# First routing in groups of sequences during attention, one row region per expert

### What is the reference?

```python
x = L0_attn_x                                   # (16, 256, 128)
x = x + attention(layernorm(x))                 # 8 heads of 64, causal softmax
x = x + moe(layernorm(x))                       # 8 experts, F = 512
x = x + linear_attention(layernorm(x))          # 16 heads of 8
x = x + capacity_moe(layernorm(x))              # 8 experts, F = 256

def moe(x):                                     # each token goes to one expert
    logits = x @ Wr + br
    idx = argmax(logits, -1); gate = softmax(logits, -1)[idx]
    return gate * (gelu(x @ W1[idx] + b1[idx]) @ W2[idx] + b2[idx])
```

### What does the change do?

The first routing is done in six groups of sequences, of 4, 4, 2, 2, 2 and 2. Each is routed inside the attention pipeline: a group's logits, argmax and flags in the step of its last logits, its ranks on TensorE one sequence later, and its places, rows and slots two sequences later. Running row counters (`next_row`) are carried from group to group. Each expert has a region of 4096 rows in `sorted0`, so a row's place doesn't depend on later groups. GpSimd scatters one tile after each pair of heads, from the step after a group's slots on. At the end VectorE works out which expert each of the 39 tiles belongs to and the row at which it starts, and SyncE loads each tile from a row read into a register. The pad fill covers all regions and is written by ten transfers in place of 78. The attention loops are unrolled in the program for all engines. The 16 filler matmuls ahead of each expert stage are gone.

```diff
+GROUPS = ((0, 4), (4, 4), (8, 2), (10, 2), (12, 2), (14, 2))
+LAG = 4
...
-    sorted0 = nc.dram_tensor("sorted0", (MAXT * P, ROW), fp32, kind="Internal").ap()
+    sorted0 = nc.dram_tensor("sorted0", (E * NTOK + MAXT * P, ROW), fp32, kind="Internal").ap()
...
+        RANK = T + TB * E
+        def rank_bank(g):
+            return Mb if sum(GROUPS[g]) + LAG <= B else Ob
+        group_at = {b0 + n - 1 + LAG: g for g, (b0, n) in enumerate(GROUPS)}
...
-            for dst in (sorted0, sorted1):
-                with sp.Fori(0, MAXT) as t:
-                    sp.dma_start(dst[bass.ts(t, P), :], pad[:, :]).then_inc(padded, 16)
+            for e in range(E + 1):
+                n = NT if e < E else MAXT
+                region = sorted0[e * NTOK:e * NTOK + n * P, :].rearrange("(t p) c -> p t c", p=P)
+                sp.dma_start(region, bc(pad[:, None, :], [P, n, ROW])).then_inc(padded, 16)
+            sp.dma_start(sorted1.rearrange("(t p) c -> p t c", p=P), bc(pad[:, None, :], [P, MAXT, ROW])).then_inc(padded, 16)
...
+                if r == 0:
+                    sp.wait_ge(rows_known, 1)
                 def load_rows(k, n, turn):
+                    if r == 0:
+                        row = sp.value_load(rows0[0:1, bass.ds(k, 1)], min_val=0, max_val=E * NTOK + (MAXT - 1) * P)
+                        tile = src[bass.ds(row, P), :]
+                    else:
+                        tile = src[bass.ts(k, P), :]
                     wait(sp, rs("y_out", r), k - RING + 1)
-                    sp.dma_start(xr[:, n, :], src[bass.ts(k, P), :]).then_inc(row_in[r][n], 16)
+                    sp.dma_start(xr[:, n, :], tile).then_inc(row_in[r][n], 16)
...
-            steady(pool, 4, 4, B + 2, attention)
-
-            pool.wait_ge(padded, 16 * 2 * MAXT)
-            for r, dst in ((0, sorted0), (1, sorted1)):
-                pool.wait_ge(rs("slot_ready", r), 1)
-                for t in range(NT):
-                    if t == NT - 4:
-                        pool.sem_inc(few_left[r], 1)
-                    pool.indirect_dma_start(dst, bass.IndirectOffsetOnAxis(ap=slots[:, t:t + 1].bitcast(u32), axis=0),
-                                            xt[:, t, :], None).then_inc(rs("scattered", r), 16)
+                    if (b, j) in scatter_at:
+                        g, t = scatter_at[b, j]
+                        if g == 0 and t == 0:
+                            pool.wait_ge(padded, 16 * (E + 2))
+                        pool.wait_ge(rs("slot_ready", 0), g + 1)
+                        scatter(0, sorted0, t)
+            def scatter(r, dst, t):
+                pool.indirect_dma_start(dst, bass.IndirectOffsetOnAxis(ap=slots[:, t:t + 1].bitcast(u32), axis=0),
+                                        xt[:, t, :], None).then_inc(rs("scattered", r), 16)
+            scatter_at = {}
+            for g, (b0, n) in enumerate(GROUPS):
+                for k in range(TB * n):
+                    slot = NPAIR * (b0 + n + 5) + 3 + k
+                    scatter_at[slot // NPAIR, slot % NPAIR] = (g, TB * b0 + k)
+            for b in range(B + 8):
+                attention(b, b % 2, b // 2)
+            for r in range(2):
+                if r == 1:
+                    pool.wait_ge(rs("slot_ready", 1), 1)
+                    for t in range(NT):
+                        scatter(1, sorted1, t)
...
+                    if j == 3 and b - 1 in group_at:
+                        group_ranks(group_at[b - 1])
...
-            steady(pe, 4, 5, B + 3, attention)
+            def group_ranks(g):
+                wait(pe, rs("oh_ready", 0), g + 1)
+                n = E * TB * GROUPS[g][1]
+                flags = ohb[:, :, :].rearrange("p e t -> p (e t)")[:, 0:n]
+                pe.matmul(rank_bank(g)[:, RANK:RANK + n], before_b, flags, start=True, stop=True)
+                pe.matmul(rank_bank(g)[:, RANK + n:RANK + 2 * n], ones_b, flags, start=True, stop=True).then_inc(rs("rank_ps", 0), 1)
+            for b in range(B + 5):
+                attention(b, b % 2, b // 2)
...
-            def keep_busy(r):
-
-                pe.wait_ge(few_left[r], 1)
-                for _ in range(16):
-                    pe.matmul(bank[7][:, :], cb[:, IDENT:IDENT + P], cb[:, 0:512], start=True, stop=True)
-
-            ranks(0, 1)
-            keep_busy(0)
...
-            keep_busy(1)
...
+                    if j == 3 and b in group_at:
+                        group_softmax(group_at[b])
...
+            def group_softmax(g):
+                n = TB * GROUPS[g][1]
+                act.wait_ge(rs("exp_in", 0), g + 1)
+                act.activation(few(rc, n, g % 2), few(rb, n), ACT.Exp).then_inc(rs("exp_out", 0), 1)
+            for b in range(B + 4):
+                attention(b, b % 2, b // 2)
...
-            softmax(0)
...
+                    if j == 0 and b - 2 in group_at:
+                        group_places(group_at[b - 2])
...
+                    if j in (1, 2) and b - 2 in group_at:
+                        (group_rows, group_slots)[j - 1](group_at[b - 2])
+                    if j >= 1 and b in group_at:
+                        (group_logits, group_argmax, group_flags)[j - 1](group_at[b])
...
+            def tiles_of(g):
+                b0, n = GROUPS[g]
+                return TB * b0, TB * n
+            def group_logits(g):
+                t0, n = tiles_of(g)
+                if g == 0:
+                    dve.wait_ge(loaded_w, 16 * 9)
+                logit, top = few(lg, n), tm[:, 0:n]
+                ps = by_token[:, E * t0:E * (t0 + n)].rearrange("p (t e) -> p e t", e=E)
+                link(dve.tensor_tensor(logit, ps, bc(br_sb[:, :, None], [P, E, n]), ALU.add))
+                link(dve.tensor_reduce(top, logit.rearrange("p e t -> p t e"), AX.X, ALU.max))
+                dve.tensor_tensor(few(rb, n), logit, bc(top[:, None, :], [P, E, n]), ALU.subtract).then_inc(rs("exp_in", 0), 1)
+            def group_argmax(g):
+                t0, n = tiles_of(g)
+                hit = few(ra, n)
+                link(dve.tensor_tensor(hit, few(lg, n), bc(tm[:, None, 0:n], [P, E, n]), ALU.is_equal))
+                link(dve.tensor_tensor(hit, hit, bc(ewt[:, :, None], [P, E, n]), ALU.mult))
+                link(dve.tensor_reduce(tn[:, 0:n], hit.rearrange("p e t -> p t e"), AX.X, ALU.max))
+            def group_flags(g):
+                t0, n = tiles_of(g)
+                link(dve.tensor_tensor(few(oh, n), few(ra, n), bc(tn[:, None, 0:n], [P, E, n]), ALU.is_equal))
+                dve.tensor_copy(few(ohb, n), few(oh, n)).then_inc(rs("oh_ready", 0), 1)
+            def group_places(g):
+                t0, n = tiles_of(g)
+                dve.wait_ge(rs("rank_ps", 0), g + 1)
+                flat = "p e t -> p (e t)"
+                rank = rank_bank(g)[:, RANK:RANK + E * n].rearrange("p (e t) -> p e t", e=E)
+                tot = rank_bank(g)[:, RANK + E * n:RANK + 2 * E * n]
+                link(dve.tensor_tensor_scan(few(rb, n, 1).rearrange(flat), after[n // TB][:, :, :].rearrange(flat), tot, 0.0,
+                                            ALU.mult, ALU.add))
+                link(dve.tensor_tensor(few(rd, n), few(rb, n, 1), tot.rearrange("p (e t) -> p e t", e=E), ALU.subtract))
+                link(dve.tensor_tensor(few(rd, n), few(rd, n), rank, ALU.add))
+            def group_rows(g):
+                t0, n = tiles_of(g)
+                link(dve.tensor_tensor(few(rd, n), few(rd, n), bc(next_row[:, :, None], [P, E, n]), ALU.add))
+                link(dve.tensor_tensor(next_row[:, :], next_row[:, :], few(rb, n, 1)[:, :, n - 1], ALU.add))
+                link(dve.tensor_tensor(few(rd, n), few(rd, n), few(oh, n), ALU.mult))
+            def group_slots(g):
+                t0, n = tiles_of(g)
+                link(dve.tensor_reduce(tn[:, 0:n], few(rd, n).rearrange("p e t -> p t e"), AX.X, ALU.add))
+                dve.tensor_copy(slots[:, t0:t0 + n], tn[:, 0:n])
+                dve.wait_ge(rs("exp_out", 0), g + 1)
+                link(dve.tensor_reduce(tm[:, 16:16 + n], few(rc, n, g % 2).rearrange("p e t -> p t e"), AX.X, ALU.add))
+                dve.reciprocal(xt[:, t0:t0 + n, GATE], tm[:, 16:16 + n]).then_inc(rs("slot_ready", 0), 1)
+            for b in range(B + 6):
+                attention(b, b % 2, b // 2)
...
+            def row_of_tile():
+                link(dve.tensor_scalar(skipped[:, :], padc[:, :], -1.0, float(NTOK), ALU.mult, ALU.add))
+                link(dve.tensor_tensor(tcmp[:, :, :], tcmp[:, :, :], bc(skipped[:, None, :], [P, MAXT, E]), ALU.mult))
+                link(dve.tensor_reduce(rowf[:, :], tcmp[:, :, :], AX.X, ALU.add))
+                link(dve.tensor_tensor(rowf[:, :], rowf[:, :], k128[:, :], ALU.add))
+                dve.tensor_copy(rows0[:, :], rowf[:, :]).then_inc(rows_known, 1)
...
-            dve.wait_ge(loaded_w, 16 * 9)
-            logits(0)
-            first_equal(lg[:, :, :])
-            dve.wait_ge(rs("exp_out", 0), 1)
```

(56 more changed lines are left out.)

### What did one profiled run look like?

One profiled execution on the slowest core, in us unless ns is written; L12 is line 12 of the kernel. 1 busy time (PEld: TensorE's weight loads), 2 busy tenths in 40 slices (PEclk: granted clock), 3 DMA queues, 4 the chain that ended last, 5 costly groups with the idle time before them and its releaser, 6 DMA issues.

```text
span 797.8 us, 15931 instructions
## 1 busy us (share of the span) xinstructions
PE 580.9 (73%) x3745; PEld 429.4 (54%) x3747; DVE 503.5 (63%) x1815; ACT 402.9 (51%) x1476; POOL 383.8 (48%) x556
## 2 busy tenths in 40 slices
PE   4999999999999997021999749999997301033992
PEld 2677777777777765010999714455554200013872
DVE  3675566666666654501788549999999477402871
ACT  1677777667777774100676525677775300001550
POOL 1463444433443444275355446777776100474774
PEclk9999999999999999555999959999999555555996
DMA  9823100000000000012122140000000000011330
GB/s 330 295 83 85 33 2 0 0 0 0 0 0 0 0 2 1 14 54 61 52 68 67 36 105 0 2 2 0 0 0 0 0 0 1 24 54 54 100 100 17
DMA packets 37102, 32.79 MB, mean 41 GB/s; under 512 B 5784, under 2 KB 34203, under 8 KB 36800
## 3 DMA queue, kind: packets, MB, share of 16 engines
q1 hardware_dynamic: 32512, 23.73, 10.0%
q0 software_dynamic: 4544, 8.54, 3.2%
HBM read 18.45 MB, written 14.71 MB: 42 GB/s over the span
## 4 chain that ended last, share of the span: by engine, by line
DVE 21%; PE 15%; issue 10%; POOL 8%; DMA 2%; DVEq 1%; ACT 1%; POOLq 0%; SPq 0%; ACTq 0%
POOL sorted L400 7%; PE bank L623 6%; PE bank L631 5%; DVE num L1238 5%; DVE geT L1320 2%; DVE arena L1225 2%; DVE yl L1259 1%; PE bank L616 1%; DVE ph L1212 1%; DVE lden L1250 1%; DVE rdn L1254 1%; DVE fn L973 1%; DVEq L1188 1%; DVE arena L1232 1%; DVE xt L1266 1%
## 5 line engine op out<-in xcount | busy, mean ns | idle before, releaser
L378 POOL TENSOR_TENSOR pr<-pr,rden 128x256 f32<-128x256 f32 x64 | 39.4, 616 | 161.8 <-DVE rden L1023 160.8
L400 POOL DMA_INDIRECT sorted<-xt,slots x64 | 61.7, 965 | 97.4 <-DVE slots L1153 78.5
L866 ACT ACTIVATE fnT<-bank 128x128 f32<-128x128 f32 x78 | 22.2, 284 | 170.7 <-PE bank L616 170.4
L1014 DVE CUSTOM_DVE_ANT_0 sneg<-bank,cf 128x128 f32<-128x128 f32 (+1 forms) x256 | 76.2, 354 | 45.8 <-PE bank L496 45.6
L973 DVE TENSOR_SCALAR fn<-xr 128x128 f32<-128x128 f32 x78 | 28.3, 363 | 86.1 <-DMA xr<-sorted 85.6
L791 ACT ACTIVATE pr<-sneg,mneg 128x128 f32<-128x128 f32 x128 | 50.4, 394 | 60.0 <-DVE mneg L1014 60.0
L422 POOL TENSOR_TENSOR arena<-ph,lv 128x1024 f32<-128x1024 f32 x32 | 62.4, 1950 | 28.6 <-DVE ph L1212 28.6
L473 PE MATMUL bank<-nT,wqkv_sb 128*128 128x256 f32 x256 | 71.9, 405 | 0.8 <-ACT nT L826 0.8
L623 PE MATMUL bank<-fnT,arena 128*128 128x128 f32 x468 | 69.4, 287 | 0.0
L687 PE MATMUL bank<-arena,cf 128*128 128x512 f32 x128 | 68.0, 615 | 1.7 <-POOL arena L422 1.6
L631 PE MATMUL bank<-arena,hT 128*128 128x128 f32 x468 | 67.3, 281 | 0.4 <-ACT hT L874 0.3
(11 more groups left out here) (190 smaller groups left out, 1400.8 us busy)
## 6 DMA issues: line engine op xcount, KB each, us to landing
sorted<-pad SPq DMA_DIRECT2D x78, 66.0 KB, 1.7
xr<-sorted SPq DMA_DIRECT2D x78, 66.0 KB, 1.8
w_sb<-in_w SPq DMA_DIRECT2D x1, 4624.0 KB, 14.3
xt<-in_x SPq DMA_DIRECT2D x4, 512.0 KB, 8.9
w_sb<-in_w SPq DMA_DIRECT2D x1, 2048.0 KB, 17.9
xt<-x_mid SPq DMA_DIRECT2D x4, 512.0 KB, 6.0
sorted<-xt,slots POOLq DMA_INDIRECT x64, 2.3
wqkv_sb<-in_wqkv SPq DMA_DIRECT2D x1, 768.0 KB, 6.6
```

The costliest lines, as they stand in the source:

```text
L400: pool.indirect_dma_start(dst, bass.IndirectOffsetOnAxis(ap=slots[:, t:t + 1].bitcast(u32), axis=0), xt[:, t, :], None).then_inc(rs("scatt ...
L1014: ins = dve.tensor_tensor_reduce(sneg[:, h % 4, tb:2 * tb + 1, :].rearrange("p n s -> p (n s)"), Sb[h % 2][:, tb * P:(2 * tb + 1) * P], ma ...
```

### How long did it take before?

| | us |
|---|---|
| time, median of 3 (lowest to highest) | 800.59 (800.33 to 801.11) |
| the profiled execution's own time | 799.59 |
| its span in the trace | 797.8 |
| PE busy (share of the span) | 580.9 (73%) |
| DVE busy | 503.5 (63%) |
| ACT busy | 402.9 (51%) |
| POOL busy | 383.8 (48%) |
| POOL scatters to the sorted arrays, 64 | 61.7 busy, 0.965 each |
| SP loads of sorted tiles, 78 of 66.0 KB | 1.8 each from issue to landing |

### Did it help?

The kernel now needs 3.7% less time.

The changed kernel takes 770.3 us (median of 4, 769.39 to 772.78) against 800.46 us (800.0 to 801.11): ratio 0.9628, 95% interval 0.9603 to 0.9652. The profiled execution took 769.39 us, its span is 767.0 us.

A forecast was written before the change was run, and what follows sets the result against it. TensorE was taken to limit attention, followed by a 54.9 us gap of almost only routing. From 800.6 us, 38 us gained in the gap and 4 us lost in attention gave 767 us, range 759 to 777.

The forecast's parts named there:

- What stood in the gap: Between last logits and first expert tile: 54.9 us, almost only routing; first tile would come near 338, 38 us gained.
- 3.9 were counted: Last logits to the fifth group's first scatter: about 13 VectorE operations, 2.9 us, plus 1 us to the start.
- the 4.1 of before: End of the gap: the first expert tile follows the last scatter's start by 4.1 us, as before the change.
- SyncE's slack: Expert tile loads: the added register read per tile would fit in SyncE's idle time; no size given.
- The cost in the attention: Inside attention: in-order delays from added scatters and small operations reaching TensorE would cost an estimated 4 us.
- The 16 us of VectorE work: Four groups inside attention: 18 added VectorE operations a group, some 4 us each group, mostly fitting into 97 us idle.
- 0.22 were counted: Group routing on VectorE: an estimated 0.22 us from start to start of small operations for 32 elements.
- The unrolled program and the padding: During attention: 22.6 MB pad fill takes 81 us at 280 GB/s, done before first scatter near 180; code stalls only if slower.
- The fillers: Ahead of the expert stage: dropping the filler matmuls costs nothing, as the mean clock is 0.53 from 320 to 376 us.
- The way to slower: In attention: scatters, small operations and code stalls exposed, 30 + 16 + 14 us against 38, giving 822 us; slower 0.04.

### Why was the prediction right, and one term too small?

The prediction was 767 us, range 759 to 777, from 38 us gained in the gap and 4 us lost in the attention. Measured: 770.3 us. The gap gave the 38; the attention lost 4.4 us more than was said, and 1.3 us came off behind the first expert tile, which nothing had forecast. The main cause of the gain is that 24 of the first routing's 32 scatters now run while TensorE works on the attention, where they cost nothing. With all 32 sent after the attention the kernel took 799.24 us, with the scatters where the change put them 770.3 us, and before the change 800.46 us.

- **What stood in the gap: right in its sum.** It was said that 54.9 us lay between the last logits and the first expert tile, mostly scatters at 1.27 us, and that about 17 us would remain. It is 16.97 us. Two parts erred against each other. GpSimd's first scatter of the fifth group started 3.1 us after the last logits, where 3.9 were counted; the first tile followed the start of the last scatter by 5.06 us, where the 4.1 of before were carried over. All the changed variants traced show the latter (5.0 to 5.2 us). The load's issue now stands 3.2 us behind that start instead of 2.3 (344.62 behind 341.40; 374.11 behind 371.82 before). In the new code it reads the tile's row into a register first, which was said to fit into SyncE's slack. Whether that read is the cause isn't shown: no run takes it away.
- **The cost in the attention: the step that failed, in size.** The prediction put the delays that reach TensorE, because the added work stands in order on its engines, at "an estimated 4 us", for scatters and small operations together. It was 8.4 us (last logits at 321.04 before, 329.49 after), and 8.3 us of it belong to the group routing. With the scatters in the attention but no routing work, the last logits came at 321.19 us; with the routing work but no scatters, at 329.37 us.
- **Why it was more than 4.** The 16 us of VectorE work for the groups inside attention were set against 97 us of idle time as if idle time could take them anywhere. They stand in order ahead of the masked maxima. From the sixth sequence to the fourteenth the lag of the residuals grew to 4.3 us only, although most of the group work lies there. In the wind-down it grew faster: the interval between the residuals of the fourteenth and fifteenth sequence went from 13.15 to 16.47 us, 3.3 of the 8.4. That TensorE has other work meanwhile in the steady part, and little in the wind-down, is the likely reason and was not tested. And the operations were longer than estimated: the 62 group operations that start before 316 us are busy for 23.9 us, 0.38 each, where 0.22 were counted. At 19 of them VectorE's operation ran to the end of one of GpSimd's scalings of the probabilities and took 0.40 to 1.08 us, 14.6 us in all. The other 43 take 9.3 us, 0.22 each as estimated. With the durations that such operations have while GpSimd is free (0.16 to 0.23 us), the 19 would take an estimated 3.8 us, so some 10.8 us are time held up by GpSimd. Five of the 19 lie between the fourteenth and fifteenth residual and hold 2.9 us of it.
- **The unrolled program and the padding: right.** The larger fill, 22.6 MB, was said to take 81 us at 280 GB/s. It ran at 251 and 253 GB/s over 40 to 120 us, which makes it an estimated 90 us, and was over by about 120 us, 80 us ahead of the first scatter (203.25 us, said 180). With scatters late and no routing work, so that only unrolling and fill were left in the attention, the last logits came at 320.45 us.
- **The fillers: right for this kernel.** It was said that dropping them costs nothing, since the clock was low at the first tile anyway. With them back the kernel took 771.95 us. The granted clock was at its upper level from 341 to 344 us, as their last ones ended, at the lower one again from 346.5 to 351 us, and over the first 8 us of the expert stage 0.70 against 0.69 without them.
- **The way to slower** (30 us of scatters, 16 of small operations and 14 of code stalls, all exposed) did not come true: the scatters' exposure was nil, no run showed a stall of the unrolled code (last logits at 320.45 us with the loops unrolled, 321.04 before), and of the group work 8 us were exposed.

The shortened VectorE chain, the other half of the change, made the gap 12.9 us shorter on its own (54.88 to 41.99 us with late scatters) and cost 8.3 us of attention, and by the medians nothing was left of it (799.24 against 800.16 us in the same session); in the traced executions the first expert tile came 4.6 us earlier. It is worth its place as what lets the scatters start early.

### What carries over to other kernels?

- Work moved under a busy stage was free here on the engine with slack on both sides of its critical operation (GpSimd: 24 scatters of about 1 us between scalings, no delay). It was not free on the engine that feeds the limit in order, whatever its idle share (VectorE: 8 us of delay with 97 of 280 us idle). Price it by what stands directly behind it, and look hardest at the wind-down (here 3.3 of the 8.4 us in one interval between sequences).
- When a chain and the transfers that it releases are moved together, time each alone: here the transfers carried 25 to 29 us and the chain by itself 1 us by the medians, 5 us by the traces.

### What did the hardware show that was not expected?

Small VectorE operations were held up by GpSimd's elementwise work, to its end. Changed kernel, one such pair:

```profile
158.69 1.04 POOL L415 TENSOR_TENSOR pr<-pr,rden 128x512 f32<-128x512 f32 x1
158.74 1.07 DVE L1181 TENSOR_TENSOR ra<-lg,tm 128x64 f32<-128x64 f32 x1
159.84 0.23 DVE L1182 TENSOR_TENSOR ra<-ra,ewt 128x64 f32<-128x64 f32 x1
```

L1181 ends at 159.81, 0.08 us after GpSimd's operation (159.73). L1182, of the same kind and size, takes 0.23 us with GpSimd free. The same is seen at 19 places before 316 us, each ending 0.02 to 0.08 us behind GpSimd's operation: on 16 operations with two operands in SBUF (0.40 to 1.08 us, where operations of this kind and of the same or half the size take 0.14 to 0.23 with GpSimd free) and on three casts to the slots (0.59 and 0.73 us; 0.17 for the smaller form with GpSimd free). A reduction under the same GpSimd operation isn't held: this one lies wholly within GpSimd's L413 and L415, which follow each other from 308.84 to 310.45 us.

```profile
308.84 0.61 POOL L413 TENSOR_TENSOR pr<-pr,rden 128x256 f32<-128x256 f32 x1
309.41 1.04 POOL L415 TENSOR_TENSOR pr<-pr,rden 128x512 f32<-128x512 f32 x1
```

```profile
308.89 0.59 DVE L1211 CAST slots<-tn 128x4 int32<-128x4 f32 x1
309.39 0.20 DVE L1213 TENSOR_REDUCE tm<-rc 128x4 f32<-128x32 f32 x1
309.63 0.18 DVE L1214 RECIPROCAL xt<-tm 128x4 f32<-128x4 f32 x1
309.72 0.78 DVE L1181 TENSOR_TENSOR ra<-lg,tm 128x32 f32<-128x32 f32 x1
```

The cast ends at 309.48, just behind L413 (309.45), and L1181 at 310.50, just behind L415 (310.45). The Trainium skill, "SBUF — State Buffer", section "Who interferes with whom", says that a VectorE instruction with two SBUF inputs contends with a GpSimd instruction that reads SBUF, that copies and casts can, and that a reduction never does on this chip; the trace agrees in all three, with the numbers above. How much of the attention's 8.4 us this lock makes up was not isolated: it lengthened the group operations inside the attention by an estimated 10.8 us of busy time. As that is more than the 8.4, part of it cost the attention nothing.
